# GpSimd waits for batch 0's preparation; VectorE makes the first low parts itself

### Which function is being tuned?

```python
xn = _layernorm(x, axis=-1)
s = _L0_attn_ref(xn, Wq, Wk, Wv, Wo)          # 16 heads of 16, 4 key heads, rotary on half of a head
g = _silu(_L0_ffn_ref(xn, w_gate_up, w_down)) # down(silu(gate) * up), 1024 inner columns
x = x + s * g
...
# the second block: linear attention, and one of 8 experts per row, gated in the same way
```

### What was edited?

GpSimd no longer makes the low parts of weight pieces 0 and 1 and of batch 0's rows: VectorE does, after it has normalized both batches and before it prepares batch 0. GpSimd waits until that preparation is done, then makes pieces 2 and 3 and starts on batch 1, with a wait for the first split maxima (`mparts_ready`) between its second and third stage. ScalarE takes over the bf16 identity and the PSUM copies of batch 1's transposed rows, and copies batch 0's projections before it rounds piece 2. In the plan only gate 0 stands ahead of the stack's transposes; up 0 moves into the score loop, gate 2 goes ahead of up 1, and the fill items that stood ahead of the scores are made up for behind them.

```diff
--- before.py
+++ after.py
@@ -267,7 +267,9 @@
         for _ in range(n):
             emit()
 
-    early(2 * KD)
+    up0, gate2 = fill[KD:2 * KD], fill[4 * KD:5 * KD]
+    fill[KD:5 * KD] = [*up0, *fill[2 * KD:3 * KD], *gate2, *fill[3 * KD:4 * KD]]
+    early(KD)
 
 
     stacks = [("stack_T", 0, c) for c in STACK_ORDER]
@@ -277,13 +279,13 @@
         plan.append(("score", m))
         if m in (0, 1, 3, 4, 6, 7, 9):
             plan.append(stacks[3 + (0, 1, 3, 4, 6, 7, 9).index(m)])
-        elif m in (2, 5, 8, 10, 12, 14):
-            if emit()[0] in ("gated", "hidden"):
+        elif m in (5, 8, 10, 11, 12, 14):
+            if emit() == ("hidden", 0):
                 later.append(plan.pop())
     plan += [("max_parts", 0)] + later
     early(1)
     plan += [("max_rows", 0)]
-    early(5)
+    early(7)
     start = spent
 
     clock = Clock()
@@ -741,9 +743,7 @@
                     xk = xnT[:, k, S * b:S * b + S]
                     nc.gpsimd.tensor_tensor(x_low(b, k), xk, x_high(b, k).bitcast(F32), ALU.subtract).then_inc(s["x_low_ready"], 1)
 
-            lower_weights(0)
-            lower_weights(1)
-            lower_rows(0)
+            pool.wait_ge(s["parts_done"], 1)
             lower_weights(2)
             lower_weights(3)
 
@@ -756,6 +756,8 @@
                 pool.wait_ge(s["pool_step"], steps[0])
 
             for stage in range(4):
+                if stage == 2:
+                    pool.wait_ge(s["mparts_ready"], 1)
                 prepare(1, stage, pool, nc.gpsimd, chain)
             lower_rows(1)
 
@@ -821,6 +823,8 @@
                     nc.scalar.activation(xn[:, j, 0:D], x[:, j, :], ACT.Identity, scale=st1[:, 4, j:j + 1], bias=st1[:, 5, j:j + 1]
                                          ).then_inc(s["rows_norm"], 1)
 
+            act.wait_ge(s["const_loaded"], 16)
+            nc.scalar.activation(identb[:], ident, ACT.Copy).then_inc(s["identb_ready"], 1)
             for k in range(KD):
                 act.wait_ge(s["xnT_psum"], k + 1)
                 nc.scalar.activation(xnT[:, k, 0:S], ps[:, k, :], ACT.Copy).then_inc(s["xnT_ready"], 1)
@@ -846,9 +850,11 @@
             round_weights(1)
             for k in range(KD):
                 round_rows(0, k)
+            projections(0)
+            for k in range(KD):
+                act.wait_ge(s["xnT_psum"], KD + k + 1)
+                nc.scalar.activation(xnT[:, k, S:2 * S], ps[:, KD + k, :], ACT.Copy).then_inc(s["xnT_ready"], 1)
             round_weights(2)
-            projections(0)
-            act.wait_ge(s["xnT_psum"], B * KD)
             round_weights(3)
 
             act.wait_ge(s["first_part"], 1)
@@ -1020,12 +1026,19 @@
                 for stage in range(4):
                     norm_root(b, stage)
                 apply_norm(0, b)
-            dve.wait_ge(s["const_loaded"], 16)
-            nc.vector.tensor_copy(identb[:], ident).then_inc(s["identb_ready"], 1)
-
+
+            def lower_weights(piece):
+                k, lo = weight_pieces[piece]
+                dve.wait_ge(s["w_high_ready"], piece + 1)
+                w = wgu[:, k, lo:lo + INTER]
+                nc.vector.tensor_tensor(w_low(k, lo, lo + INTER), w, w_high(k, lo, lo + INTER).bitcast(F32), ALU.subtract).then_inc(s["w_low_ready"], 1)
+
+            lower_weights(0)
+            lower_weights(1)
+            dve.wait_ge(s["qkv_psum"], TB)
             for k in range(KD):
-                dve.wait_ge(s["xnT_psum"], KD + k + 1)
-                nc.vector.tensor_copy(xnT[:, k, S:2 * S], ps[:, KD + k, :]).then_inc(s["xnT_ready"], 1)
+                dve.wait_ge(s["x_high_ready"], k + 1)
+                nc.vector.tensor_tensor(x_low(0, k), xnT[:, k, 0:S], x_high(0, k).bitcast(F32), ALU.subtract).then_inc(s["x_low_ready"], 1)
 
 
             def qkv1_bias(j):
```

### What did one profiled run look like?

How to read it: one execution, slowest core, us unless ns; L and a number is a source line. 1 busy time by engine, 2 the same in 40 slices (tenths; PEclk the granted TensorE clock), 3 DMA queues, 4 the chain that set the end, 5 groups by cost and what they waited for, 6 DMA issues and landing times.

```text
span 370.6 us, 4637 instructions
## 1 busy us (share of the span) xinstructions
PE 326.3 (88%) x1598; PEld 191.5 (52%) x1598; DVE 239.2 (65%) x473; ACT 154.4 (42%) x279; POOL 62.8 (17%) x64
## 2 busy tenths in 40 slices
PE   3849859999999999999999999989968999999730
PEld 3426636545555454455554555556554576666420
DVE  3999895977666677877958510499793644433305
ACT  1614722476766655553664555203113322332300
POOL 4372480000011000000000000014570111211211
PEclk9958997999999999999999999996998999999965
DMA  7960000000000000000000050093029960111015
GB/s 262 405 161 0 2 0 3 0 3 1 0 4 0 3 0 3 0 0 3 2 2 1 0 171 2 2 371 138 31 92 329 435 240 30 30 42 44 17 44 200
DMA packets 9914, 28.46 MB, mean 77 GB/s; under 512 B 1342, under 2 KB 6559, under 8 KB 8608
## 3 DMA queue, kind: packets, MB, share of 16 engines
q1 hardware_dynamic: 8976, 26.01, 19.3%
q0 software_dynamic: 912, 2.12, 1.5%
HBM read 24.86 MB, written 5.55 MB: 82 GB/s over the span
## 4 chain that ended last, share of the span: by engine, by line
PE 72%; DVE 17%; DMA 4%; issue 2%; POOL 2%; ACT 1%; DVEq 0%; SPq 0%; POOLq 0%
PE ps L1532 11%; PE ps L1477 8%; PE ps L1445 8%; PE ps L1545 7%; PE ps L1467 7%; PE ps L1586 6%; PE ps L1600 6%; PE ps L1608 5%; PE ps L1382 3%; DVE xn L1014 3%; PE ps L1407 2%; DVE nmax L1069 2%; POOL slot_rows L779 2%; PE ps L1361 2%; PE ps L1576 1%
## 5 line engine op out<-in xcount | busy, mean ns | idle before, releaser
L1069 DVE TENSOR_REDUCE nmax<-ps 128x1 f32<-128x512 f32 x128 | 85.8, 688 | 34.4 <-PE ps L1445 33.7
L880 ACT ACTIVATE shared<-ps 128x512 f32<-128x512 f32 x128 | 74.2, 594 | 53.9 <-PE ps L1467 52.8
L1445 PE MATMUL ps<-experts 96*128 96x512 bf16 x128 | 48.2, 384 | 1.8 <-DVE experts L1076 1.2
L1467 PE MATMUL ps<-experts 99*128 99x512 bf16 x128 | 48.5, 382 | 0.0
L1545 PE MATMUL ps<-shared,experts 128*128 128x256 f32 x128 | 38.0, 386 | 0.0
L1477 PE MATMUL ps<-shared,experts 128*32 128x512 f32 x256 | 34.1, 605 | 0.3 <-ACT shared L880 0.3
L1445 PEld LDWEIGHTS ps<-experts 96*128 96x128 bf16 x128 | 12.5, 98 | 36.8 <-DVE nmax L1069 18.2
L1545 PEld LDWEIGHTS ps<-shared,experts 128*128 128x128 f32 x128 | 23.3, 191 | 9.7 <-issue 3.4
L1382 PE MATMUL ps<-late_weights,xnT 128*128 128x512 f32 (+1 forms) x64 | 25.0, 542 | 0.7 <-DVE shared L1035 0.7
L769 POOL TENSOR_TENSOR experts<-experts,late_weights 128x768 f32<-128x768 f32 x1 | 1.8, 1809 | 130.9 <-ACT experts L870 130.9
L888 ACT ACTIVATE experts<-ps 96x1024 bf16<-96x1024 bf16 x18 | 18.0, 1020 | 12.5 <-PE ps L1407 12.4
(11 more groups left out here) (204 smaller groups left out, 536.3 us busy)
## 6 DMA issues: line engine op xcount, KB each, us to landing
experts<-in_experts SPq DMA_DIRECT2D x8, 1536.0 KB, 10.6
shared<-in_wgu SPq DMA_DIRECT2D x1, 2048.0 KB, 11.1
slot_rows<-in_empty SPq DMA_DIRECT2D x1, 1950.0 KB, 19.6
late_weights<-slot_rows SPq DMA_DIRECT2D x9, 130.0 KB, 2.3
x<-in_x SPq DMA_DIRECT2D x2, 512.0 KB, 5.7
shared<-in_wdn SPq DMA_DIRECT2D x1, 1024.0 KB, 13.1
shared<-expert_results SPq DMA_DIRECT2D x4, 256.0 KB, 3.7
out_x<-x SPq DMA_DIRECT2D x4, 256.0 KB, 2.0
```

The costliest lines, as they stand in the source:

```text
L880: nc.scalar.activation(probs[:, n % 2, hh, :], ps[:, 2 + hh % 2, :], ACT.Exp, scale=float(HD) ** -0.5).then_inc(s["exp_done"], 1)
L1069: nc.vector.tensor_reduce(nmax[:, 4 * t + hh:4 * t + hh + 1], ps[:, m % 2, :], AX, ALU.max, negate=True).then_inc(s["max_done"], 1)
L1445: nc.tensor.matmul(ps[:, m % 2, :], qs[0:KS, b, GR * g + hh, P * t:P * t + P], ks[0:KS, b, g, :], start=True, stop=True).then_inc(s["score ...
L1467: nc.tensor.matmul(ps[:, 2 + hh % 2, :], ks[0:KM, b, g, P * t:P * t + P], qs[0:KM, b, GR * g + hh, :], start=True, stop=True).then_inc(s[" ...
```

### How fast was the old version?

| what | value |
|---|---|
| median of 3 executions (lowest to highest) | 370.25 us (370.02 to 370.71) |
| the profiled execution: span | 370.6 us |
| busy share of PE, DVE, ACT, POOL | 88%, 65%, 42%, 17% |
| normalization of batch 0 on VectorE (L1014, four instructions) | 1.39 us, from 9.60 |
| PSUM copies of batch 1's transposed rows on VectorE (L1028, two) | 1.29 us, from 25.14 |
| identity cast on VectorE (L1024) | 214 ns |
| second sine product on VectorE (L602, 128x320 as L601) | 0.41 us, from 29.71 |
| a four-element step of the inverse root on VectorE (L633) | 162 ns |
| PE busy in the stretch 20 to 30 us, and its granted clock | 5.76 of 10 us, 0.50 |
| PE busy in the stretch 40 to 50 us, and its granted clock | 9.79 of 10 us, 1.00 |
| PE busy in the stretch 62 to 150 us, and its granted clock | 87.67 of 88 us, 1.00 |

### What did the forecast say?

VectorE's chain was taken to bound the kernel until about 62 us, then TensorE. The terms 8.2 + 1.8 - 0.4 - 2.2 = 7.4, with one more for clock about 8.4 us, gave 361.8 us, between 359.3 and 364.8.

### Did it help?

The edit saved 2.7% of the run time.

The changed kernel takes 359.92 us (median of 4, 359.31 to 361.57), the kernel before beside it 370.42 (370.02 to 370.71): ratio 0.9725, 95% interval 0.9688 to 0.9763, about 10 us less. The traced execution of after took 360.29 us, with a span of 358.5. A span is 1.8 to 2.0 us shorter than its execution's time in these runs; by that the trace of before, with a span of 370.6, comes from an execution some 2 us above that kernel's median (one of 372.43 us had a span of 370.5).

A forecast was written before the change was run, and what follows sets the result against it.

The forecast's parts named there:

- VectorE's preparation 8.2 us earlier: Before the scores: 10.2 us from idle GpSimd and 1.5 from ScalarE's help, less 3.6 for added subtractions.
- The return of 10.2 us: VectorE's instructions stretched beside GpSimd (normalizations, a four-element step, first sine product) give back 5.9 + 2.2 + 2.1 us.
- the cost of the low parts: VectorE's added subtractions, two of 128x1024 and two of 128x512, estimated at 3.6 us.
- The first gating: It enters the score loop: priced at 0.6 us, entered in the sum as 0.4 us lost.
- The split of the maxima, 1.8 us won: GpSimd now waits there; the split's third step, 1.99 us beside GpSimd, was to give 1.8 us back.
- Six more matmuls behind the scores: Two fill items move from idle time before the scores to behind them: 0.37 us per matmul, 2.2 us lost.
- One microsecond won by a better clock at the fills: If the shorter pause before the fills keeps TensorE's granted clock up, one more us won.
- Time won before the first prob matmul reaches the end: From about 62 us TensorE is busy almost without a gap (87.67 of 88 us), so earlier gains should reach the end.
- The strongest way to a slower end: TensorE, with less early fill, enters the score loop at half clock, costing some 10 us: about 372 us.

The follow-up runs named there:

- second set: The changed kernel measured once more, unchanged, against the kernel before: 361.14 us (359.67 to 361.56), ratio 0.9739.

### Why was the prediction right?

The main cause of the outcome is that GpSimd no longer works beside VectorE. In the kernel before, its subtractions between 14.9 and 29.4 us lengthened VectorE's instructions by 10.2 us. Adding 7.65 us of useless GpSimd subtractions to the changed kernel made VectorE's preparation and the first score 6.0 us later and the kernel about 6 us slower (366.14 us, ratio to before 0.9904 instead of 0.9725 and 0.9739), though only 3.1 us of the delay were left at the first prob matmul of its trace, where the fills ran at a higher clock; giving the low parts back to GpSimd at their old time took away all but about 2.5 us of the gain (367.76 us). With ScalarE's part of the change undone the kernel was as fast as with it (361.10 us, beside 361.14).

The forecast was 361.8 us in a range of 359.3 to 364.8; measured were 359.92 and, in a second set, 361.14. Step by step:

- VectorE's preparation 8.2 us earlier: it was 8.8. The return of 10.2 us and the cost of the low parts (3.6 estimated, 16.21 to 19.77 us measured) were both right. With GpSimd held and nothing else changed the preparation ended at the same time, because VectorE then waits 2.16 us for transposes and makes its old copies and cast.
- The first gating (VectorE's product on gate 0) in the score loop, the stretch of sixteen score matmuls: 0.4 us lost in the sum, though the forecast priced it at 0.6 and gave no reason for the difference. Nothing was lost: from the first score to the split of the maxima 12.24 us passed before and 12.27 after.
- The split of the maxima, 1.8 us won: the split itself fell from 3.7 to 0.8 us, since the casts and the last step beside the third were long too. But a wait that the forecast did not have took 2.3 us of these 2.9. Up 0 had moved into the loop, its last product (`hidden`, L1133) was put behind the split, and the next fill, ahead of the transposes of the split maxima, needed the bank that this product frees:

```profile
44.31 0.80 PE L1545 MATMUL ps<-xn,late_weights 128*128 128x512 f32 x1 [2.23 <-DVE experts L1133]
```

So the fill began 0.7 us after the split's end, and its three matmuls took 1.65 us ahead of the transposes, at the lower clock after a standstill of 2.23 us; in the kernel before they ran ahead of the split, from 50.58 us. The transposes gained 0.6 us over the scores in the first trace and 1.3 in the second, where the three matmuls took 0.96 us. GpSimd's wait was never taken out alone, so what it is worth at the end is not shown.

- Six more matmuls behind the scores, 2.2 us lost: from these transposes to the first prob matmul it was 7.28 us before and 8.59 after in the first trace, 7.98 in the second, so 0.7 to 1.3 us lost. The further matmuls come last, at the higher clock, where one takes 0.23 us and not the 0.37 of the forecast.
- One microsecond won by a better clock at the fills: not in the first trace, where the first fifteen fill matmuls took 0.38 us each, against 0.37 for the eighteen in the kernel before. The pause before them is 2.2 us instead of 3.8, and TensorE still came out of it at the lower clock in both traces of the change (5.65 and 5.23 us for the fifteen), but not in that with ScalarE's part undone, after the same pause (3.66 us).
- Time won before the first prob matmul reaches the end: the 170.5 us of attention behind it were the same in every run. TensorE is not busy almost without a gap to the end, as the forecast had it: in the kernel before it was idle for 17.8 of the last 22.0 us. That did not matter, since what the end then waits for is shifted with the rest.

The sum of 8.4 us stood close to the 8.2 us of the first trace at the first prob matmul (9.4 in the second), in part by luck: in the first trace its terms missed by +0.6, +0.4, -1.2, +0.9 and -1.0 us, which nearly cancel. The medians lie further apart, 10.5 and 9.5 us. What the traces differ by behind the attention is granted clock in the projections, the first expert tiles and the drain: from the first prob matmul to the end 304.0 and 304.5 us in two traces of the change, 307.9 in that of before, 304 to 306.6 with other edits. The trace of before is one of the longer executions of its kernel, some 2 us above the median. That the change earns the better of these is not shown; a longer series of both kernels on one chip would tell.

The strongest way to a slower end, a score loop at half clock, did not come: the loop had a granted clock of 1.00. The real danger was another. With GpSimd merely held, the kernel was slower than before (375.60 us), because TensorE's gate and up products waited for low parts until 39.4 us. The change pays since VectorE makes the first low parts and up 0 leaves the front. With the old order of the fills put back and all else of the change kept, the kernel took 364.79 us (ratio 0.9874), about half of the gain; its first score came 7.0 us later than in the first trace of the change and its first prob matmul 1.2, and how much of the missing half is the order and how much granted clock stays open.

### What carries over to other kernels?

Read VectorE's SBUF instructions beside GpSimd's timeline: where instructions of equal shape differ by a microsecond or more, the sum of the differences is what GpSimd's work costs there, and it falls on whatever VectorE does at that time, down to four-element steps. Work moved to an idle GpSimd is not free while VectorE is the chain; but holding GpSimd back pays only if nobody waits for its results, so see first who needs them. Behind a pause of TensorE, compare several executions before a microsecond or two of difference is given to the change.

### What did the runs show of the hardware?

- VectorE and GpSimd took turns, whole instruction by whole instruction. With the low parts given back to GpSimd, a GpSimd subtraction of 128x1024, VectorE's of 128x1280, a second of GpSimd and a VectorE cast overlap from 25.5 us on; they end at 28.13, 29.48, 31.69 and 32.37 us, each a little under its own length (1.49, 2.35 and 0.83 us) after the one before. So GpSimd is held as well: its second subtraction took 3.61 us against 2.35 alone.
- Short instructions were held as long as others. Beside five useless GpSimd subtractions of 1.47 us a 128x4 step of 0.16 us took 1.35 and four normalizations 6.08 instead of 1.38; another 128x4 step between them kept its 0.16.
- What reads PSUM was not held: in the changed kernel, with GpSimd busy 8.60 of the 10 us from 30 to 40, VectorE's reductions kept their mean of 688 ns and the gating product beside it took 0.68. The Trainium skill, page "SBUF — State Buffer", section "Who interferes with whom", has it that the two engines share a pair of SBUF ports as an exclusive lock, and that a VectorE instruction with at most one SBUF input, outside the two-port modes, stays clear of it; these rows agree.
- A subtraction of 128x1024 with two SBUF inputs took 1.18 us on VectorE (2.36 for two) and 2.35 on GpSimd.
